# Attention inside an adaLN block: exp banks that turn over four steps, one signal per half of the maxima, and exp lanes on both sides of the maxima lanes

**Trace summary.** The page is one execution under the profiler, slowest core; times in us unless marked ns, Lnnn a source line. Parts: engine busy times, 40 slices in busy tenths (PEclk is TensorE's granted clock), DMA queues, the critical chain, the costliest instruction groups (busy, mean ns, idle before and its releaser), DMA issues.

```text
span 825.0 us, 34858 instructions
## 1 busy us (share of the span) xinstructions
PE 806.2 (98%) x14912; PEld 468.1 (57%) x14912; DVE 734.8 (89%) x1012; ACT 613.7 (74%) x1356; POOL 366.0 (44%) x984
## 2 busy tenths in 40 slices
PE   7998999999999999999999999999999999999998
PEld 3534555555555555555555555555555555556655
DVE  7897999999999999999999999999999999676876
ACT  4546888888888888888888888888888888741221
POOL 6753445544444444444444444444444444435500
PEclk9999999999999999999999999999999999989999
DMA  5342014101010101010101010111011110000000
GB/s 188 57 142 58 20 45 97 44 20 44 21 44 21 44 21 44 21 44 20 37 28 38 27 34 29 35 30 35 31 30 35 29 36 3 3 1 14 13 5 22
DMA packets 25151, 31.15 MB, mean 38 GB/s; under 512 B 9626, under 2 KB 20780, under 8 KB 24148
## 3 DMA queue, kind: packets, MB, share of 16 engines
q1 hardware_dynamic: 23808, 28.18, 12.7%
q10 hardware_dynamic: 1188, 0.75, 0.3%
HBM read 23.14 MB, written 4.19 MB: 33 GB/s over the span
## 4 chain that ended last, share of the span: by engine, by line
PE 88%; DVE 5%; SPq 2%; ACT 1%; issue 1%; POOL 1%; DMA 1%; DVEq 0%; ACTq 0%; POOLq 0%
PE ps L1375 33%; PE ps L1325 31%; PE ps L1270 12%; PE ps L1421 3%; PE ps L1411 3%; PE ps L1412 3%; ACT probs L808 1%; PE ps L1215 1%; PE ps L1188 1%; DVE m_part L955 1%; SPq L327 1%; DVE stats L858 1%; PE ps L1222 1%; SPq L354 0%; PE ps L1341 0%
## 5 line engine op out<-in xcount | busy, mean ns | idle before, releaser
L955 DVE TENSOR_REDUCE m_part<-ps 128x1 f32<-128x1024 f32 x512 | 603.5, 1220 | 46.5 <-PE ps L1270 40.9
L808 ACT ACTIVATE probs<-ps 128x512 f32<-128x512 f32 x1024 | 529.1, 602 | 111.2 <-PE ps L1375 111.2
L1270 PE MATMUL ps<-moved,held 24*128 24x512 bf16 x3072 | 405.8, 378 | 1.1 <-DVE m_part L955 0.7
L1375 PE MATMUL ps<-moved,held 25*128 25x512 bf16 x3072 | 378.4, 377 | 3.7 <-DMA moved<-mTs 3.0
L1325 PE MATMUL ps<-probs,v_head 128*32 128x128 f32 x8192 | 279.2, 277 | 2.1 <-issue 0.3
L1325 PEld LDWEIGHTS ps<-probs,v_head 128*32 128x32 f32 x8192 | 210.1, 110 | 121.3 <-ACT probs L808 110.3
L1375 PEld LDWEIGHTS ps<-moved,held 25*128 25x128 bf16 x3072 | 149.7, 92 | 132.1 <-ACT probs L808 34.8
L572 POOL TENSOR_TENSOR acc<-acc,pv_part 128x128 f32<-128x128 f32 x192 | 87.4, 455 | 127.9 <-ACT pv_part L783 127.9
L579 POOL TENSOR_TENSOR rs<-ctxT,minus_one 128x4 f32<-128x4 f32 x64 | 65.2, 1018 | 156.7 <-DVE ctxT L972 156.7
L1270 PEld LDWEIGHTS ps<-moved,held 24*128 24x128 bf16 x3072 | 107.1, 92 | 38.0 <-DVE m_part L955 4.5
L546 POOL TENSOR_SCALAR m_max<-m_part 128x1 f32<-128x1 f32 x256 | 67.3, 263 | 61.2 <-DVE m_part L955 60.9
(11 more groups left out here) (141 smaller groups left out, 336.7 us busy)
## 6 DMA issues: line engine op xcount, KB each, us to landing
moved<-q_parts_scratch SPq DMA_DIRECT2D x30, 288.0 KB
moved<-k_parts_scratch SPq DMA_DIRECT2D x30, 144.0 KB
moved<-mTs SPq DMA_DIRECT2D x256, 1.5 KB
held<-q_parts_scratch SPq DMA_DIRECT2D x120, 24.0 KB
k_parts_scratch<-parts_k SPq DMA_DIRECT2D x1, 1536.0 KB, 5.3
q_parts_scratch<-parts_q SPq DMA_DIRECT2D x4, 384.0 KB, 5.5
held<-k_parts_scratch SPq DMA_DIRECT2D x30, 48.0 KB
x_sb<-_attn_hidden_states_dram SPq DMA_DIRECT2D x4, 256.0 KB, 4.7
```

What stands on the lines that cost most here:

```text
L808: nc.scalar.activation(probs[:, NB * k % PSLOTS + exp_slot(turn(k, last), half, lane), :], ps[:, exp_bank(turn(k, last), half, lane), :], ...
L955: nc.vector.tensor_reduce(m_part[:, mu // UNIT % 2, mu % UNIT, half:half + 1], ps[:, bank:bank + 2, :].rearrange("p a n -> p (a n)"), AX_X ...
L1270: ins = mm(ps[:, MB + 2 * half + lane - 2, :], held[row:row + BLOCK, b, mu % NT * P:(mu % NT + 1) * P], lanes_m(b)[row:row + BLOCK, g, hal ...
L1375: ins = mm(ps[:, exp_bank(turn(k, last), half, lane), :], held[row:row + ROWS_E, b, kt * P:(kt + 1) * P], lanes_e(b)[row:row + ROWS_E, j, ...
```

**Timings so far.**

| what | value |
|---|---|
| time, median of 3 runs | 826.16 us (825.38 to 840.6) |
| the profiled execution's own time, its span | 826.81 us, 825.0 us |
| PE busy | 806.2 us (98%) |
| DVE busy | 734.8 us (89%) |
| ACT busy | 613.7 us (74%) |
| PE in the chain that ended last | 88% |
| reductions of the maxima (L955), mean | 1220 ns, x512 |
| exponentials (L808), mean | 602 ns, x1024 |
| granted TensorE clock | 0.991 |

**Computes.**

```python
h = _layernorm(x) * (1 + ca) + sa                 # x: 1 x 2048 x 128
q, k, v = h @ Wq + bq, h @ Wk + bk, h @ Wv + bv   # 16 heads of 8, rotary on q and k
scores = einsum('bhqd,bhkd->bhqk', q, k) / sqrt(8)
probs = softmax(scores)
ctx = einsum('bhqk,bhkd->bhqd', probs, v)
x = x + ga * ctx
h = _layernorm(x) * (1 + cb) + sb
x = x + gb * experts(h)                           # 8 experts, silu(gate) * up, weighted
```

**Patch.** The four exp banks are shifted by one each step, so the bank of an exp is `(2 * half + lane + k) % 4`, and the context's bank is `k % 4`. The one wait on `p_done` per half becomes one per half and lane, in front of that lane's first part. Exp lane 0 is issued first, then the two maxima lanes with their wait, then exp lane 1; before, both exp lanes came first. Both maxima lanes of a half raise `m_full` once, not twice. The slots in `probs` become fixed, and the banks of the expert gates swap.

```diff
 def turn(k, last):
-    return 0 if last and k > LONE else k % 2
+    return min(k, LONE + 1) if last else k

 def exp_bank(t, half, lane):
-    return 1 + 2 * half if lane else 2 * ((t + half) % 2)
+    return (2 * half + lane + t) % NB

-def exp_slot(t, half, lane):
-    return 3 * half if half == lane else 1 + (t + half) % 2
+def exp_slot(half, lane):
+    return 2 * half + lane

+def gate_bank(n):
+    return 2 * ((n + 1) % 2)

 def context_bank(k, last):
-    return SPARE if last and k > LONE else 2 * (k % 2)
+    return SPARE if last and k > LONE else k % NB
...
             def reduce_half(tile, mu, half):
-                dve.wait_ge(m_full, NB * tile + 2 * half + 2)
+                dve.wait_ge(m_full, 2 * tile + half + 1)
...
             def max_pass(mu, half, g):
...
-                    if g == SPLITS - 1:
-                        ins.then_inc(m_full, 1)
+                if g == SPLITS - 1:
+                    ins.then_inc(m_full, 1)
...
+                    fixed = last and k > LONE + 1
                     for half in range(2):
-                        if not first or k > 0:
-                            early = 1 if last and k > LONE + 1 else 0
-                            pe.wait_ge(p_done, NB * step - 1 + half - (early if half == 0 else 0))
                         for part in range(SPLITS):
-                            for lane in (half, 1 - half):
-                                if (half == 1 and lane == 0 and part == 0 and (not first or k > 1)
-                                        and not (last and k > LONE + 1)):
-                                    pe.wait_ge(ev_done, step - 1)
+                            for lane in range(2):
+                                if lane == 1 and do_max:
+                                    if part == 0:
+                                        pair_free(PAIR * p + mu, half)
+                                    max_pass(mu, half, part)
+                                if part == 0 and fixed:
+                                    pe.wait_ge(p_done, NB * (step - 1) + 2 * half + lane + 1)
+                                elif part == 0 and half == 1 and lane == 1:
+                                    if not first or k > 1:
+                                        pe.wait_ge(ev_done, step - 1)
+                                elif part == 0 and (not first or k > 0):
+                                    pe.wait_ge(p_done, NB * (step - 1) + 2 * half + lane + 2)
                                 ins = mm(ps[:, exp_bank(turn(k, last), half, lane), :],
...
-                            if do_max:
-                                if part == 0:
-                                    pair_free(PAIR * p + mu, half)
-                                max_pass(mu, half, part)
```

More of the change, by code:

```diff
@@ L807, in pair @@
                         act.wait_ge(s_full[lane], 2 * step + half + 1)
-                        nc.scalar.activation(probs[:, NB * k % PSLOTS + exp_slot(turn(k, last), half, lane), :],
+                        nc.scalar.activation(probs[:, NB * k % PSLOTS + exp_slot(half, lane), :],
                                              ps[:, exp_bank(turn(k, last), half, lane), :], ACT.Exp,
@@ L826, in silu @@
                     act.wait_ge(h_ok, n - 1)
-                nc.scalar.activation(sg[:, n % 2, :], ps[:, 2 * (n % 2), :], ACT.Silu).then_inc(silu_done, 1)
+                nc.scalar.activation(sg[:, n % 2, :], ps[:, gate_bank(n), :], ACT.Silu).then_inc(silu_done, 1)
             def second_norm(n):
@@ L1120, in hidden @@
                     dve.wait_ge(down_mm, n - 1)
-                nc.vector.tensor_tensor(hh[:, n % 2, :], sg[:, n % 2, :], ps[:, 2 * (n % 2) + 1, :],
+                nc.vector.tensor_tensor(hh[:, n % 2, :], sg[:, n % 2, :], ps[:, gate_bank(n) + 1, :],
                                         ALU.mult).then_inc(h_ok, 1)
@@ L1321, in context @@
                     for lane in range(2):
-                        slot = probs[:, (NB * k + exp_slot(turn(k, last), half, lane)) % PSLOTS, :].rearrange(
+                        slot = probs[:, (NB * k + exp_slot(half, lane)) % PSLOTS, :].rearrange(
                             "p (b c q) -> p c b q", b=TPB, c=TPB)
@@ L1410, in gate_up @@
                     pe.wait_ge(h_ok, n - 1)
-                mm(ps[:, 2 * (n % 2), :], wg_sb[:, e, :], hT[:, col], start=True, stop=True)
-                mm(ps[:, 2 * (n % 2) + 1, :], wu_sb[:, e, :], hT[:, col], start=True, stop=True).then_inc(gu_mm, 1)
+                mm(ps[:, gate_bank(n), :], wg_sb[:, e, :], hT[:, col], start=True, stop=True)
+                mm(ps[:, gate_bank(n) + 1, :], wu_sb[:, e, :], hT[:, col], start=True, stop=True).then_inc(gu_mm, 1)
             def down(n):
```

**Estimate beforehand.** The attention's steps of 2.58 us were taken to bound the kernel; 0.09 us less in each of 249 steps, down to about 2.49 us, made 22 us, so 804 us, between 788 and 825.

**Effect.** The edit saved 0.62% of the run time.

| | before | after |
|---|---|---|
| time, median of 17 runs each | 827.88 us | 822.74 us |
| ratio, 95% interval | | 0.9938 (0.9916 to 0.9960) |
| span of the profiled execution | 825.0 us | 823.0 us |

The change makes the kernel faster by 0.6%, some 5 us, where 22 us were forecast.

What follows compares the result with a forecast made beforehand.

Steps and rivals of the forecast that it cites:

- TensorE's loader idles 0.20 us until the third exp of the step has left its bank: Between the context's weight loads and the next scores: a 0.20 us wait for the third exp, which lane 0 and maxima could fill.
- the 0.2 us per step that the prediction took off the way to the first exp: From context to next first exp: with two exps awaited instead of three, up to 0.2 us less per step.
- VectorE then limits: After the change VectorE's reductions and transposes, 2.41 us per step, set the floor; about 2.49 us per step was expected.
- The context's wait on the first exp stays: At each step's start the context still waits for that step's first exp; the change was said to leave this, no size given.
- The single signal is worth nothing: Raising the maxima's signal once per half instead of twice was said to gain nothing that could be seen.
- The way to a slower kernel: Maxima waiting for VectorE ahead of lane 1 in TensorE's queue: 0.13 us per step, 32 us, 858 us; slower by over 2% 0.07.

**Why the prediction was wrong.**

**The main cause.** The kernel became 0.6% faster and no more because the wait that the change loosens was almost idle. Each ordinary step is held at 2.575 us by a ring, a chain of waits that comes back to its start one step later, and the change leaves this ring as long as it was: from the context's weight loads to those of the next scores 1.01 us, from there to the first exp 0.91 us, the exp and its signal 0.65 us, and then the context again, which writes into the bank that this exp has read. In the changed kernel, cutting the first exp to a quarter of its columns shortened the steps from 2.583 us (the average with one step of 2.67 us in 16) to 2.538 us; halving VectorE's second reduction of a step left them at 2.583; both cuts together gave 2.417. What the change can be shown to have won is the 0.04 us by which the wait for a step's third exp bound 5 of every 16 steps: putting that single wait back into the changed kernel took 32 steps from 82.64 to 83.04 us, against 83.05 before the change. In the 208 steps that can be compared this is 2.7 us, and an estimated 0.41 x 8 = 3.3 us over all 256, where 5.1 us were measured (3.3 to 7.0 by the interval of the ratio). Whether there is more to it, and where, was not isolated. That 822.74 us lies inside the forecast range of 788 to 825 us is due to the width of the range and not to the reasoning: 22 us were forecast from that wait, and 2.7 us of it can be shown.

**The step that failed: "TensorE's loader idles 0.20 us until the third exp of the step has left its bank".** This hole, between the context's last weight load and the first of the next scores, was to be filled. The profile names the exp as the releaser, and the third exp did end some 0.09 us before the load in ordinary steps, which looked like cause and effect. But in the changed kernel, where the load waits for the second exp, the hole is still 0.20 us although that exp had ended 0.57 us before the load; and with the first exp cut as well it is 0.20 us and the profile names no engine. It needed no experiment: in the kernel before, the routing logits follow a context, and wait only for a result of VectorE that was complete at 715.46 us, 2.50 us before their first load. Weight loads, 716.9 to 718.5 us:

```profile
716.95 0.81 PEld L1325 LDWEIGHTS ps<-probs,v_head 128*32 128x32 f32 x32 [0.42 <-issue]
717.96 0.63 PEld L1341 LDWEIGHTS ps<-wr_sb,hT 128*128 128x128 f32 x5 [0.20 <-issue]
```

The same 0.20 us, put down to no engine. So the hole follows a context whatever is waited for; in each of these places the next matmuls have another shape than the context's (128 rows, 32 columns at a time). The Trainium skill, page "TensorEngine Tiling (Array Packing)", section Key Properties, says that changing the tiling mode drains the engine. These traces fit that, with 0.20 us after a context and 0.42 us at the least ahead of one, but no run here kept the shape and removed the gap, so this cause of the hole is not shown. Shown is that the wait is not its cause: the 0.2 us per step that the prediction took off the way to the first exp were not there to take, and what was there was 0.04 us in 5 of 16 steps.

**"VectorE then limits", at 2.49 us a step.** It never came to that, and the 2.49 us, about halfway between VectorE's 2.41 us of work per step and the 2.58 us of the step, was no sum of waits. VectorE's ring over two steps is real, 2.538 us a step when the first exp is cut, but it lies 0.04 us below the ring of the first exp, so even a shorter first exp would have won only some (2.583 - 2.538) x 249 = 11 us (the kernel with that cut took 812.82 us in one run, 9.9 us less). The 22 us needed both to give way. The 2.417 us with both cuts is not VectorE's floor either, near as it lies to 2.41 us: VectorE idles 0.59, 0.48 and 0.38 us in the three steps from 400 us on.

**"The context's wait on the first exp stays"** was said and was right, and it should have led the sum: the parts of its ring before the change, 1.01 + 0.92 + 0.65 us, already make the 2.58 us of the step. Of these the prediction shortened the 1.01 us, which has the hole in it, and that could only come true if the hole had been a wait.

**"The single signal is worth nothing"** held as far as the runs tell: with the new order and the single signal alone the kernel took 826.95 us, 0.9995 of before (0.9972 to 1.0018), and kept the 2.62 us steps.

**The way to a slower kernel**, maxima that wait for VectorE and so hold up exp lane 1 behind them, did not cost time. The wait itself shows: TensorE's loader waits for VectorE ahead of the maxima 38.4 us in 205 times from 130 to 700 us, against this line before:

```profile
PEld ps L1270 <- DVE m_part L955: 0.7, 2, 0.5
```

With the new banks but the maxima behind both exp lanes, as before, it is 0.7 us in 2 times again, and the steps of the two kernels are the same, 82.64 us with the change and 82.63 us with the banks alone for 32. Lane 1's scores are read by the second and the fourth exp, and ScalarE still idles 0.35 us only ahead of the first. VectorE's timeline of the kernel after, 400 to 411 us, shows the even rhythm:

```profile
404.51 2.36 DVE L960 TENSOR_REDUCE m_part<-ps 128x1 f32<-128x1024 f32 x2
406.78 0.30 DVE L977 STREAM_TRANSPOSE ctxT<-acc 128x128 f32<-128x128 f32 x1
407.08 2.35 DVE L960 TENSOR_REDUCE m_part<-ps 128x1 f32<-128x1024 f32 x2
409.66 2.36 DVE L960 TENSOR_REDUCE m_part<-ps 128x1 f32<-128x1024 f32 x2 [0.22 <-PE ps L1275]
```

The pairs of reductions start 2.57 to 2.58 us apart, with a transpose between them or without.

**What to carry to other kernels.**

Before a gap is put down to the engine that the profile names, compare the end of that engine's instruction with the end of the gap, and look for the same gap where that wait is absent. When a step's length is already the sum of one ring of waits, loosening a wait that ends none of the ring's parts wins little; the step lengths show in which steps it does end one, here those of 2.62 against 2.575 us. And where two rings lie within 0.04 us of each other, cutting one shows little: cut both, and the next limit appears, here 2.417 us.

**What the runs showed of the hardware.**

TensorE's loader stood idle 0.20 us after a context (0.23 us where the third exp's wait bound) and at least 0.42 us ahead of one, whatever waits were loosened: 0.62 of the 2.417 us of the shortest step measured. How much of this TensorE's matmuls, which end later than their loads, lost with it was not measured.

The 5 of 16 steps in which the third exp's wait bound are those in which the program puts one more wait ahead of the first scores. From copy 32 to copy 239 the steps of 2.62 us all have k % 16 equal to 0, 4, 8 or 12, where TensorE also waits for the shift by the maxima (`shift`), or to 9, where it also waits for the maxima lanes' next heads (`heads_m`). In the kernel after these waits are still there and the steps take 2.575 us. That two waits in a row are slower when the last of them has only just been met is a guess; no run took the other wait away.
